# Third expert chunk moved behind the convolution, router in four parts around the gated products

## What was changed

The third chunk (number 2) of the experts leaves its place between attention and the second LayerNorm and runs behind the convolution, right before the fourth, in the turns that have an image c. The attention output starts in the second chunk's last step. The router on VectorE is cut in four, and the gated products of the convolution stand between the parts. The first LayerNorm's steps are spread over the third and the fourth chunk, and its scaling, which partly ran in the next turn's first chunk, now ends in the fourth.

```diff
@@ -72,6 +72,8 @@
 LN_CHAIN = 3 + 3 * NEWTON
 GN_CHAIN = 8 + 3 * NEWTON
 R_GAP = 12
+R_SECOND = 16
+R_SHARE = 18
 R_CHAIN = 20
 HG = NCK // 2
 XR = H // NCK
@@ -494,9 +496,8 @@
                 if c is not None:
                     residual(c)
                     root_rows(c, 0)
-                    ln_low(c.n * 2, ln_lo, range(0, HG))
                     root_rows(c, 1)
-                    ln_low(c.n * 2, ln_lo, range(HG, NCK))
+                    ln_low(c.n * 2, ln_lo, range(NCK))
                 if m is not None:
                     store(m)
 
@@ -615,13 +616,16 @@
                 first, last = range(0, HG), range(HG, NCK)
                 hidden(m, 0, {1: when(a, lambda: ln_turn(a.n * 2, 0, split1, [0])),
                               2: when(a, lambda: ln_turn(a.n * 2, 0, split1, [1])),
-                              3: when(a, lambda: ln_high(a.n * 2, last)),
                               5: when(a, lambda: ln_turn(a.n * 2, 0, split1, [2])),
                               6: when(a, lambda: ln_turn(a.n * 2, 0, split1, [3]))})
                 if a is not None:
                     exp_keys(a)
-                hidden(m, 1, {2 + k: when(c, split_image, c, k) for k in range(NCK)})
-                hidden(m, 2, {3: when(a, attention_out, a, first), 5: when(a, attention_out, a, last)})
+                hidden(m, 1, {**{2 + k: when(c, split_image, c, k) for k in range(NCK)},
+                              7: when(a, attention_out, a, first)})
+                if a is not None:
+                    attention_out(a, last)
+                if c is None:
+                    hidden(m, 2)
                 if a is not None:
                     L = a.n * 2 + 1
                     ln_square(L, 1, range(NCK))
@@ -644,11 +648,10 @@
                 if c is not None:
                     for ck in range(NCK):
                         gate(c, ck)
-                hidden(m, 3, {1: when(c, lambda: ln_square(c.n * 2, 0, first)),
-                              4: when(c, lambda: ln_square(c.n * 2, 0, [2])),
-                              5: when(c, lambda: ln_square(c.n * 2, 0, [3])),
-                              6: when(c, lambda: ln_high(c.n * 2, [0])),
-                              7: when(c, lambda: ln_high(c.n * 2, [1]))})
+                    hidden(m, 2, {1: lambda: ln_square(c.n * 2, 0, first),
+                                  3: lambda: ln_square(c.n * 2, 0, [2]),
+                                  5: lambda: ln_square(c.n * 2, 0, [3])})
+                hidden(m, 3, {k: (lambda k=k: ln_high(c.n * 2, [k - 2])) for k in range(2, 2 + NCK)} if c is not None else {})
                 if a is not None:
                     turn_weights(a)
                 elif c is not None:
@@ -920,12 +923,13 @@
                 v.scalar_tensor_tensor(out=cg[ck % 2][:], in0=pconv[ck][:, 0:CK], scalar=1.0 / (XS * WS),
                                        in1=gate_sb[ck % 2][:], op0=ALU.mult, op1=ALU.mult).then_inc(conv_gated, 1)
 
-            def router(a):
+            m1, k1, m2, gap, r1, k2, r2 = (top[:, i, :] for i in range(7))
+            order = desc_sb.unsqueeze(1).to_broadcast([TL, NT, E])
+
+            def router_first(a):
 
                 step = Chain(dve, r_chain, a.n * R_CHAIN)
-                m1, k1, m2, gap, r1, k2, r2 = (top[:, i, :] for i in range(7))
                 flat = "p t e -> p (t e)"
-                order = desc_sb.unsqueeze(1).to_broadcast([TL, NT, E])
                 for h in range(2):
 
                     dve.wait_ge(r_mm, a.n * 2 + h + 1)
@@ -942,15 +946,29 @@
                                             in1=lg[:].rearrange(flat), op0=ALU.mult, op1=ALU.add))
                 step(v.tensor_reduce(m2, lg2[:], AX.X, ALU.max))
                 step(v.tensor_tensor(gap, m2, m1, ALU.subtract))
+
+            def router_second(a):
+
+                step = Chain(dve, r_chain, a.n * R_CHAIN)
+                step.k = R_GAP
                 step(v.tensor_tensor(oh2[:], lg2[:], bc(m2, E), ALU.is_equal))
                 step(v.tensor_tensor(oh2[:], oh2[:], order, ALU.mult))
                 step(v.tensor_reduce(k2, oh2[:], AX.X, ALU.max))
                 step(v.tensor_tensor(oh2[:], oh2[:], bc(k2, E), ALU.is_equal))
 
+            def router_share(a):
+
+                step = Chain(dve, r_chain, a.n * R_CHAIN)
+                step.k = R_SECOND
                 dve.wait_ge(r_weights, a.n * 2 + 2)
                 for oh, weight in ((oh1, r1), (oh2, r2)):
                     step(v.scalar_tensor_tensor(out=oh[:], in0=oh[:], scalar=CS, in1=bc(weight, E), op0=ALU.mult,
                                                 op1=ALU.mult))
+
+            def router_combine(a):
+
+                step = Chain(dve, r_chain, a.n * R_CHAIN)
+                step.k = R_SHARE
                 step(v.tensor_tensor(lg[:], oh1[:], oh2[:], ALU.add))
                 twice = [TL, NT, 2, E]
                 step(v.tensor_copy(comb[:, :, 0:4:2, :], lg[:].unsqueeze(2).to_broadcast(twice)))
@@ -984,7 +1002,7 @@
 
                     return lambda: step(*args) if image is not None else None
 
-                between = {1: when(a, lambda: scale_rows(a, 2)), 2: when(a, lambda: scale_rows(a, 3))}
+                between = {}
                 for i in range(NCK):
                     between[(3, 4, 6, 7)[i]] = when(a, key_range, a, range(2 * i, 2 * i + 2))
                 experts(m, 0, between)
@@ -1007,25 +1025,43 @@
                         prepare_all()
                 if a is not None:
                     key_sum(a)
-                experts(m, 1, {2: when(a, context, a), 4: when(a, fold_query, a), 7: when(a, fold_out, a)})
-                experts(m, 2, {2: lambda: add_experts(m, 1)})
-                add_experts(m, 2)
+                experts(m, 1, {1: when(a, context, a), 3: when(a, fold_query, a), 5: when(a, fold_out, a)})
+                add_experts(m, 1)
+                if c is None:
+                    experts(m, 2)
+                    add_experts(m, 2)
                 if a is not None:
                     ln_attended(a)
                 if c is not None and a is not None:
                     split_planes(c, 0)
                     split_planes(c, 1)
                 if a is not None:
-                    router(a)
+                    router_first(a)
                 if c is not None:
+                    gated(c, 0)
+                    gated(c, 1)
+                if a is not None:
+                    router_second(a)
+                if c is not None:
+                    gated(c, 2)
+                if a is not None:
+                    router_share(a)
+                if c is not None:
+                    gated(c, 3)
+
                     L = c.n * 2
-                    for ck in range(NCK):
-                        gated(c, ck)
-
-                experts(m, 3, {1: when(c, lambda: (ln_sum(L, 0), ln_sum(L, 1), guess_root(c, 0))),
-                               4: when(c, scale_rows, c, 0),
-                               5: when(c, lambda: (scale_rows(c, 1), ln_sum(L, 2))),
-                               6: when(c, lambda: (ln_sum(L, 3), guess_root(c, 1)))})
+                    experts(m, 2, {1: lambda: (ln_sum(L, 0), ln_sum(L, 1), guess_root(c, 0)),
+                                   2: when(a, router_combine, a),
+                                   4: lambda: ln_sum(L, 2),
+                                   5: lambda: (ln_sum(L, 3), guess_root(c, 1))})
+                    experts(m, 3, {1: lambda: scale_rows(c, 0),
+                                   2: lambda: (add_experts(m, 2), scale_rows(c, 1)),
+                                   4: lambda: scale_rows(c, 2),
+                                   5: lambda: scale_rows(c, 3)})
+                else:
+                    if a is not None:
+                        router_combine(a)
+                    experts(m, 3)
                 add_experts(m, 3)
 
             pipeline(body)
@@ -1341,18 +1377,24 @@
                 if m is not None and c is not None:
 
                     pe.wait_ge(gn_chain, c.n * GN_CHAIN + 3)
-                experts(m, 1, {3: when(a, context, a), 5: when(a, fold_query, a), 7: when(a, fold_out, a)})
-                experts(m, 2, {3: when(a, attention_out, a, first), 5: when(a, attention_out, a, last)}, before=1)
+                experts(m, 1, {1: when(a, context, a), 3: when(a, fold_query, a), 5: when(a, fold_out, a),
+                               7: when(a, attention_out, a, first)})
+                if a is not None:
+                    attention_out(a, last)
+                finish(m, 1)
+                if c is None:
+                    experts(m, 2)
                 if a is not None:
                     into2, turn2 = (t2, a.par, a.n * 2 + 1, 1), (a.n * 2 + 1, 1, ln_lo2, a.n * NCK)
                     centre_tokens(*into2, first, t2_ready, a.n * NCK, ao_done, (a.n + 1) * NCK)
-                finish(m, 2)
+                if c is None:
+                    finish(m, 2)
                 if a is not None:
```

(23 more changed lines are left out.)

## The computation

```python
x = x + conv3x3(gn(x), weight * A_w) * sigmoid(conv3x3(relu(conv3x3(gn(x), se_w1)), se_w2))
t = to_tokens(x)                                   # (8, 3136, 64)
u = ln_t(t)                                        # first LayerNorm
q, k, v = split(u @ W_qkv)                         # 4 heads of 32
t = t + (context(softmax(k, axis=tokens), v) @ (q * scale)) @ W_out + b_out
u = ln_t(t)                                        # second LayerNorm
w, e = top_k(softmax(u @ router_w.T), 2); w = w / w.sum(-1)
out = u + sum(combine[:, e:e+1] * (gelu(u @ w1[e] + b1[e]) @ w2[e] + b2[e]) for e in range(8))
x = from_tokens(t + out)
```

## The kernel as it stood

| what | value |
|---|---|
| time, median of 3 runs | 792.14 us (788.73 to 794.12) |
| the profiled execution: its time, its span | 794.34 us, 792.6 us |
| TensorE (PE) busy | 663.0 us, 84% |
| VectorE (DVE) busy | 501.4 us, 63% |
| ScalarE (ACT) busy | 425.9 us, 54% |
| GpSimd (POOL) busy | 242.4 us, 31% |
| share of the chain that ended last | PE 56%, DVE 18%, ACT 12%, POOL 6%, issue 5%, DMA 2% |
| mean granted TensorE clock | 0.938 |

### Profiler output for the unedited kernel

How to read it: one execution, slowest core, us unless ns; L and a number is a source line. 1 busy time by engine, 2 the same in 40 slices (tenths; PEclk the granted TensorE clock), 3 DMA queues, 4 the chain that set the end, 5 groups by cost and what they waited for, 6 DMA issues and landing times.

```text
span 792.6 us, 17364 instructions
## 1 busy us (share of the span) xinstructions
PE 663.0 (84%) x7032; PEld 409.7 (52%) x7032; DVE 501.4 (63%) x1178; ACT 425.9 (54%) x761; POOL 242.4 (31%) x382
## 2 busy tenths in 40 slices
PE   0766796799889997899889997999889988994695
PEld 0444564465546554556546554556546554653342
DVE  6655256675677567765767576765787567355653
ACT  1233463665566656566466545676466556654442
POOL 1142523332351424243241325152343235022000
PEclk9985698799999999999989999999999999996798
DMA  6350205010501214120500232120511000100001
GB/s 178 88 125 1 45 7 124 1 33 13 122 8 43 44 39 93 41 45 3 128 21 22 45 77 53 41 45 6 125 41 29 18 7 2 43 1 1 19 24 41
DMA packets 6511, 36.48 MB, mean 46 GB/s; under 512 B 1248, under 2 KB 1824, under 8 KB 5536
## 3 DMA queue, kind: packets, MB, share of 16 engines
q1 hardware_dynamic: 5152, 28.96, 16.3%
q0 software_dynamic: 1280, 6.42, 3.5%
HBM read 21.19 MB, written 6.42 MB: 35 GB/s over the span
## 4 chain that ended last, share of the span: by engine, by line
PE 56%; DVE 18%; ACT 12%; POOL 6%; issue 5%; DMA 2%; SPq 0%; DVEq 0%; ACTq 0%; POOLq 0%
PE pz L1301 9%; PE py L1281 6%; PE pt L1156 5%; PE pc L1281 5%; PE pc L1110 4%; PE pc L1144 4%; ACT split L565 4%; PE pt L1071 3%; PE pb L1207 2%; DVE hg L980 2%; DVE ss L830 2%; ACT L607 2%; PE pc L1308 2%; PE pt L1247 2%; ACT hid L607 2%
## 5 line engine op out<-in xcount | busy, mean ns | idle before, releaser
L607 ACT ACTIVATE hid<-pz 128x392 f32<-128x392 f32 x256 | 126.3, 500 | 114.5 <-PE pz L1301 113.3
L1301 PE MATMUL pz<-split,w 128*128 128x392 f16 x512 | 132.2, 341 | 32.5 <-DVE hg L980 25.2
L457 POOL TENSOR_TENSOR split_tok<-xln,split_tok 98x512 f16<-98x512 f32 x64 | 78.0, 1244 | 132.1 <-ACT split_tok L556 132.1
L980 DVE TENSOR_TENSOR hg<-pb,hid 128x392 f32<-128x392 f32 x128 | 72.2, 564 | 49.9 <-ACT hid L607 47.4
L438 POOL TENSOR_TENSOR xp<-xf,xp 64x784 f16<-64x784 f32 x30 | 48.1, 1633 | 148.4 <-ACT xp L514 148.4
L980 DVE TENSOR_TENSOR hg<-pc,hid 128x392 f32<-128x392 f32 x128 | 72.0, 563 | 28.0 <-ACT hid L607 27.7
L1301 PEld LDWEIGHTS pz<-split,w 128*128 128x128 f16 x512 | 36.6, 100 | 88.5 <-DVE hg L980 57.1
L450 POOL TENSOR_TENSOR res<-res,cg 128x392 f32<-128x392 f32 x32 | 31.5, 1015 | 110.4 <-DVE cg L920 110.4
L1281 PE MATMUL pc<-hg,all 128*64 128x392 f32 x256 | 57.7, 531 | 8.4 <-DVE hg L980 8.4
L575 ACT ACTIVATE expk<-pt 98x512 f32<-98x512 f32 x64 | 37.4, 597 | 49.1 <-PE pt L1156 49.1
L835 DVE TENSOR_TENSOR xln<-xc,root 98x504 f32<-98x504 f32 x64 | 48.8, 798 | 21.5 <-POOL root L477 21.3
(11 more groups left out here) (213 smaller groups left out, 1239.3 us busy)
## 6 DMA issues: line engine op xcount, KB each, us to landing
xf<-in_x SPq DMA_DIRECT2D x14, 784.0 KB, 8.1
res<-in_x SPq DMA_DIRECT2D x16, 392.0 KB, 11.1
out_y<-t POOLq DMA_DIRECT2D x16, 392.0 KB, 4.4
xs<-xp SPq DMA_DIRECT2D x8, 420.5 KB, 3.9
xs<-xp SPq DMA_DIRECT2D x8, 413.2 KB, 5.4
zsh<-zt SPq DMA_DIRECT2D x72, 12.7 KB
all<-in_pack SPq DMA_DIRECT2D x1, 907.5 KB, 10.0
xf<-in_x SPq DMA_DIRECT2D x2, 448.0 KB, 6.1
```

Of the source, the lines that this page charges most:

```text
L457: g.tensor_tensor(split_tok[:, t, C:P], xln[:, t, :], split_tok[:, t, 0:C], ALU.subtract).then_inc(done, 1)
L607: s.activation(hid[j % 2][:], pz[j % 2][:, 0:CK], ACT.Gelu, scale=1.0 / (TS * WS)).then_inc(h_act, 1)
L980: v.tensor_tensor(hg[j % 4][:], pw[j % 2][:, 0:CK], hid[j % 2][:], ALU.mult).then_inc(hg_ready, 1)
L1301: last = mm(pz[j % 2][:, 0:CK], w1_16[:, part, p, :], split2[m.par][:, o:o + CK], start=(part == 0), stop=(part == 1))
```

## A guess before measuring

The prediction took TensorE, busy 84% of the span, as the bound: 2.7 us saved less 1.0 us new idle, net 1.7 us in six periods, 10 us, plus 3 us of clock: 792 - 13 = 779 us, between 766 and 793 us.

## Measured

Run time went up by 3.6%.

The changed kernel takes 820.53 us (median, 819.76 to 821.81) against 792.4 us: 1.0363 times as long, 95% interval 1.0324 to 1.0402. It is 28.1 us slower, where 13 us less was forecast.

A forecast was written before the change was run, and what follows sets the result against it.

The forecast's parts named there:

- it spreads the LayerNorm work over two chunks of products instead of one, which should halve the other 3.03 us: Last expert chunk: TensorE's waits of 0.72, 0.98 and 1.33 us for products hg, beside the first LayerNorm, should halve.
- So the 1.20 us should go: Convolution's end: TensorE's 1.20 us wait per period for gated products behind the whole router should vanish.
- The bare attention output, estimated at 1.0 us: Ahead of the second LayerNorm: GpSimd's four sums, 4.1 us, lose the third chunk's cover; 1.0 us new idle time.
- the strongest rival that I named: Attention chain wholly bare: 4.1 us per period against 2.7 saved, 8 us more over six periods, 800 us.
- Denser work there should save another 3 us over the kernel: Behind TensorE's waits, where granted clock was 0.68 from 402 to 406 us: less lost clock should save 3 us.

## Afterwards

### Why the prediction was wrong

The forecast was 13 us less; the kernel took 28.1 us more. The main cause: the change spread the first LayerNorm over the third and fourth expert chunk in such a way that in two steps of the fourth chunk VectorE's scaling stands ahead of the expert product hg (GELU times the router's share), and ScalarE's copy of the scaled rows ahead of the GELU that the same product needs. Product, scaling, copy, GELU and next product then ran one after the other, 2.5 to 2.7 us a step, with TensorE idle 0.73 and 1.81 us behind them. In the third chunk VectorE's last sum of squares likewise came into the step of the ScalarE squares that it adds, with a gap of 1.42 us on TensorE behind it. With just those two copies two steps later the changed kernel took 800.1 us instead of 820.5, with all four later 797.4 us, and with the last sum of squares a step later too 791.8 us, level with the kernel before (ratio 1.0001, 0.9981 to 1.0020). So these orders account for the whole 28 us; what else the change lost and won cancels out.

- **The failed step: "it spreads the LayerNorm work over two chunks of products instead of one, which should halve the other 3.03 us".** From the first centring to the next keys TensorE was idle 4.00 us per turn before and 7.12 us after. Of the 7.12 us, 1.06 us is a wait for the fourth gated product of the convolution (next item); the other 6.06 us are still 2.06 us more than before, where 1.5 us less was forecast. I counted how much work there is per chunk, and that did thin out. But I didn't lay the two engines' orders side by side. The added wait for hg is one of order: in the kernel before, the scaling stood at steps 4 and 5 and the copies at 6 and 7 of the fourth chunk; the change has the last two scalings and their copies both at steps 4 and 5. This could be read from the diff.
- **"So the 1.20 us should go": it moved more than it went.** This was TensorE's wait for the convolution's gated products behind the whole router on VectorE. TensorE's idle time from the gates to the first centring fell from 1.87 to 0.63 us per turn. But 1.06 us came back one step later, where TensorE needs the bank of the fourth gated product. That product starts 8.0 us after the gates in both kernels: the router instructions in front of it took 2.0 us more than before beside GpSimd's sums (1.06 and 1.12 us instead of 0.42 and 0.43, and a pair 1.57 instead of 0.88). In the changed kernel the first gain less this wait is 0.2 us per turn. Put into the kernel before alone, with the router's end at step 2 of the chunk, the split saved 3.7 us (786.8 against 790.5 us), about 0.5 us in a turn without lost clock. Beside the moved chunk, whose first centring would otherwise wait 1.97 us, it was worth 13.2 us (833.7 us with the router whole); that the split and the moved chunk would help each other was no part of the forecast.
- **The bare attention output, estimated at 1.0 us: 1.56 us per turn.** The rows below show two parts of it. ScalarE writes its outputs into two buffers, so the third and the fourth wait for GpSimd's sum of the one two back, and the fourth comes at 365.09 us. And these sums start late: the first output was there at 361.97 us, but GpSimd was still splitting the next image (xp) until 362.92 us and began its first sum at 363.00 us, 1.03 us later. The prediction had the four sums but not what GpSimd does ahead of them. No run moved this work of GpSimd, so its share of the 1.56 us is not shown. The wait was no more than 1.56 us, so the strongest rival that I named, a wholly bare chain of 4.1 us, 800 us in all, didn't happen either: the loss was in another place.
- **"Denser work there should save another 3 us over the kernel", by less lost clock: the reverse.** The work there was not denser. Four of six turns lost 1.3 to 1.5 us to a lower granted clock, 5.6 us in all, against two turns (1.3 and 2.0 us) before. With the copies later no turn lost any. Which turns lose clock stays open: two turns with the same gaps lost none, and the kernel with copies and sum later lost none at 7.6 to 7.8 us of idle time per turn, where the kernel before, at 6.9 to 7.7 us, lost clock in two.

The attention output of the changed kernel, from the timeline:

```profile
356.55 6.37 POOL L440 TENSOR_TENSOR xp<-xf,xp 64x784 f16<-64x784 f32 x4 [24.92 <-ACT xp L515]
361.39 1.07 ACT L584 ACTIVATE ao<-pt,all 128x392 f32<-128x392 f32 x2
...
363.00 3.94 POOL L467 TENSOR_TENSOR t<-ao,res 128x392 f32<-128x392 f32 x4
...
364.11 0.59 ACT L584 ACTIVATE ao<-pt,all 128x392 f32<-128x392 f32 x1 [1.26 <-POOL t L467]
...
365.09 0.59 ACT L584 ACTIVATE ao<-pt,all 128x392 f32<-128x392 f32 x1 [0.40 <-POOL t L467]
...
365.82 1.96 PE L1107 MATMUL pt<-all,t 128*98 128x128 f32 x16 [1.40 <-ACT ao L584]
```

Measured per turn, TensorE's idle time changed by -1.56 us in gates, keys and convolutions together, +1.56 us in the attention output and +3.12 us in the stage of LayerNorm and experts, or -0.50, +1.56 and +2.06 us if the wait for the fourth gated product is counted with the gates. Against the forecast (-1.20, +1.0, -1.5) only the last has the wrong sign, and it decides. Six turns of 3.12 us are 19 us. More lost clock in the six turns (5.6 us against 3.3 us) and the filling of the pipeline (3.8 us) make up most of the rest.

### What to carry to other kernels

When a step that engine A hands to engine B is slotted between the steps of a loop that runs through both, put B's half one or two steps behind A's. Here the two engines, each in its own order, closed a ring with the loop's own hand-over when both halves stood in one step: a step took the sum of four instructions, 2.5 to 2.7 us, though neither engine was full, and 1.0 to 1.2 us with the second half later. Before pricing a move by the work it spreads, write the step numbers of producer and consumer side by side: here one line with other step numbers was worth 23 us and a second one 5.6 us, and with both the change had gained nothing. A change in two parts is best tried part by part: the split of the router alone gave 786.8 us against 790.5 us.

### What the hardware showed that I had not expected

- VectorE's router instructions with two SBUF operands took 1.06 and 1.12 us instead of 0.42 and 0.43 us while GpSimd added, and a pair of them 1.57 us instead of 0.88 us. A reduction ss<-sq, with one operand, was not slowed: 0.67 us beside GpSimd's fourth sum, 0.69 us with GpSimd idle. Two operands are not the only case: with the split alone and its combine ahead of the first product, the cast comb<-lg, with one SBUF operand, took 1.12 us instead of 0.43 us beside the fourth sum. Timeline of the changed kernel:

```profile
208.77 2.18 POOL L452 TENSOR_TENSOR res<-res,cg 128x392 f32<-128x392 f32 x2 [9.07 <-DVE cg L923]
209.02 1.06 DVE L954 TENSOR_TENSOR oh<-lg,top 98x256 f32<-98x256 f32 x1
210.11 1.12 DVE L955 TENSOR_TENSOR oh<-oh,all 98x256 f32<-98x256 f32 x1
...
212.66 1.57 DVE L965 SCALAR_TENSOR_TENSOR oh<-oh,top 98x256 f32<-98x256 f32 x2
...
214.91 1.01 POOL L452 TENSOR_TENSOR res<-res,cg 128x392 f32<-128x392 f32 x1 [0.96 <-DVE cg L923]
215.22 0.67 DVE L833 TENSOR_REDUCE ss<-sq 98x8 f32<-98x512 f32 x1
```

  The Trainium skill, "SBUF — State Buffer", section "SBUF: two separate sides", says that such a VectorE instruction and a GpSimd one that reads SBUF share a port pair, held for a whole instruction by whichever starts first. The trace agrees in the main: if the two sums share their 2.18 us evenly (an estimate), the first ends at 209.86 us, and the slow instruction ends at 210.08 us, 0.22 us later, though by itself it takes 0.42 us. Pulling the gated products forward started GpSimd's sums in the middle of the router and so slowed the router by 2.0 us: the first product started 3.4 us earlier than before, counted from the gates, and the fourth no earlier.
- Small gaps cost twice here: moving ScalarE's four copies later removed 2.5 us of idle time per turn, and with it went 5.6 us of lost clock over the six turns.
